# Graph attention layer on one core: half of q's placement copies made by GpSimd, and one tile's mask made earlier

### What does this kernel compute?

```python
# x: (4096, 128) f32, adj: (4096, 4096) int32, all weights 128 x 128 f32
q = (x @ Wq).reshape(N, HEADS, DH)          # N = 4096, HEADS = 2, DH = 64
k = (x @ Wk).reshape(N, HEADS, DH)
v = (x @ Wv).reshape(N, HEADS, DV)
scores = einsum('nhd,mhd->hnm', q * SCALE, k)
scores = where(adj[None, :, :] > 0, scores, NEG_INF)
attn = softmax(scores, axis=-1)
sat = einsum('hnm,mhd->nhd', attn, v).reshape(N, V_DIM)
out = concatenate([sat[:2048] @ weightr, sat[2048:] @ weightd], axis=0) + bias
x = layernorm(x + leaky_relu(out, negative_slope=0.01), axis=-1)
```

### What was edited?

SyncE now makes only the copies that move q across partitions (8 instead of 16). GpSimd makes the 8 that stay on their partitions, as tensor_copy, four of them before tile 1's adjacency load and four behind it, all before its first d_parts. SyncE's first transpose waits for both kinds of copy. The two mask halves of tile 1 are made by VectorE behind the last v split, ahead of the second head's four masked maxima, instead of behind them.

```diff
-        Q_COPIES = 16
+        Q_COPIES = 8
+        Q_SPANS = ((1, CH // 2), (CH // 2, CH))
@@ SyncE
-            for c, to in ((1, CH // 2), (CH // 2, CH)):
+            for c, to in Q_SPANS:
                 cols = slice(c * CHUNK, to * CHUNK)
                 for part, (ready, q_part) in enumerate(((hi_split, q_hi), (lo_split, q_lo))):
                     sp.wait_ge(ready, jobs.index(("q", None, to - STEP, STEP)) + 1)
-                    for half in range(2):
-                        for h in range(HEADS):
-                            sp.dma_start(q_part[half * DH:(half + 1) * DH, h, cols],
-                                         q_stage[h * DH:(h + 1) * DH, part, cols]).then_inc(q_placed, 16)
+                    for h in range(HEADS):
+                        sp.dma_start(q_part[(1 - h) * DH:(2 - h) * DH, h, cols],
+                                     q_stage[h * DH:(h + 1) * DH, part, cols]).then_inc(q_placed, 16)
+            sp.wait_ge(q_kept, Q_COPIES)
             sp.wait_ge(q_placed, 16 * Q_COPIES)
             send(0, 0, 0)
@@ GpSimd
-            pool.wait_ge(k_placed_second, 16 * 2)
-            load_first_adj(1)
+            pool.wait_ge(w_out_ready, 1)
+            kept = 0
+            for c, to in Q_SPANS:
+                if c > 1:
+                    pool.wait_ge(k_placed_second, 16 * 2)
+                    load_first_adj(1)
+                cols = slice(c * CHUNK, to * CHUNK)
+                for part, (ready, q_part) in enumerate(((hi_split, q_hi), (lo_split, q_lo))):
+                    pool.wait_ge(ready, jobs.index(("q", None, to - STEP, STEP)) + 1)
+                    for h in range(HEADS):
+                        if kept:
+                            pool.wait_ge(q_kept, kept)
+                        kept += 1
+                        own = slice(h * DH, (h + 1) * DH)
+                        nc.gpsimd.tensor_copy(q_part[own, h, cols], q_stage[own, part, cols]).then_inc(q_kept, 1)
+            pool.wait_ge(q_kept, Q_COPIES)
             upper_send(0, 0, 0)
             lower_send(0, 0, 0)
@@ VectorE
                     if n in (3, 4):
                         mask_half(0, 0, n - 3)
+                    elif n == len(jobs) - 1:
+                        for part in range(2):
+                            mask_half(1, 1, part)
...
             top_of(1, 1)
-
-            for part in range(2):
-                mask_half(1, 1, part)
@@ TensorE
             pe.wait_ge(q_placed, 16 * Q_COPIES)
+            pe.wait_ge(q_kept, Q_COPIES)
```

More of the change, by code:

```diff
@@ L132, in gnn_layer @@
         q_placed = sem("q_placed")
+        q_kept = sem("q_kept")
         masked = sem("masked")
```

### Where does the old version spend its time?

How to read it: one execution, slowest core, us unless ns; L and a number is a source line. 1 busy time by engine, 2 the same in 40 slices (tenths; PEclk the granted TensorE clock), 3 DMA queues, 4 the chain that set the end, 5 groups by cost and what they waited for, 6 DMA issues and landing times.

```text
span 628.8 us, 18297 instructions
## 1 busy us (share of the span) xinstructions
PE 586.7 (93%) x6530; PEld 438.3 (70%) x6530; DVE 548.9 (87%) x990; ACT 476.1 (76%) x631; POOL 453.5 (72%) x294
## 2 busy tenths in 40 slices
PE   6986999999999999999999999999999999999973
PEld 4454776777777777777777777777777777777762
DVE  4798999899999999999999999999999999999942
ACT  4556878787778787787778787877787887877771
POOL 1025877888778877787778777887778777887771
PEclk9998999999999999999999999999999999999997
DMA  8999999999999999999999999999999999999662
GB/s 184 210 213 204 185 181 187 175 177 180 189 175 176 185 187 178 172 183 186 181 175 183 181 188 175 175 179 190 176 175 183 185 183 173 183 179 186 119 126 60
DMA packets 285249, 111.39 MB, mean 177 GB/s; under 512 B 266800, under 2 KB 275760, under 8 KB 284720
## 3 DMA queue, kind: packets, MB, share of 16 engines
q1 hardware_dynamic: 276448, 77.61, 65.0%
q0 software_dynamic: 8784, 33.56, 33.9%
HBM read 69.73 MB, written 2.10 MB: 114 GB/s over the span
## 4 chain that ended last, share of the span: by engine, by line
PE 49%; issue 14%; ACT 12%; DVE 11%; DMA 7%; POOL 4%; DVEq 1%; POOLq 0%; SPq 0%; ACTq 0%
PE ps L664 18%; PE ps L674 14%; ACT rows L391 7%; PE ps L680 7%; DVE rows L507 5%; DMA dt_parts<-d_parts 5%; ACT p_hi L397 5%; PE ps L681 4%; DVE mask L494 3%; PE ps L709 3%; POOL resid L320 2%; DMA mask<-in_adj_dram 1%; POOL d_parts L307 1%; PE ps L755 1%; DMA x_rows<-in_x_dram 1%
## 5 line engine op out<-in xcount | busy, mean ns | idle before, releaser
L507 DVE CUSTOM_DVE_ANT_0 rows<-ps,mask 128x1024 f32<-128x1024 f32 x256 | 307.2, 1218 | 37.2 <-PE ps L674 27.8
L391 ACT ACTIVATE rows<-rows,shift,exp_scale 128x2048 f32<-128x2048 f32 x128 | 268.5, 2098 | 0.0
L307 POOL TENSOR_TENSOR d_parts<-rows,d_parts 128x2048 f16<-128x2048 f32 x64 | 262.3, 4098 | 1.8
L397 ACT CAST p_hi<-ps 128x1024 f16<-128x1024 f32 x128 | 129.0, 1008 | 58.9 <-PE ps L674 55.6
L518 DVE TENSOR_TENSOR p_lo<-ps,p_hi 128x1024 f16<-128x1024 f32 x128 | 155.9, 1218 | 16.0 <-ACT p_hi L397 15.7
L664 PE MATMUL ps<-k_split,q_hi 128*128 128x512 f16 x512 | 153.2, 381 | 11.4 <-DVE maxes L507 11.3
L302 POOL CAST d_parts<-rows 128x2048 f16<-128x2048 f32 x64 | 121.2, 1893 | 56.7 <-ACT rows L391 47.5
L664 PE MATMUL ps<-k_split,q_lo 128*128 128x512 f16 x512 | 152.7, 380 | 0.0
L674 PE MATMUL ps<-ident,rows 128*128 128x128 f32 x1024 | 136.9, 277 | 12.8 <-ACT rows L391 11.3
L674 PEld LDWEIGHTS ps<-ident,rows 128*128 128x128 f32 x1024 | 114.5, 141 | 47.2 <-issue 23.0
L680 PE MATMUL ps<-v_split,dt_parts 128*128 128x128 f16 x1024 | 103.8, 220 | 2.4 <-DMA dt_parts<-d_parts 2.4
(11 more groups left out here) (65 smaller groups left out, 441.1 us busy)
## 6 DMA issues: line engine op xcount, KB each, us to landing
x_cols<-in_adj_dram POOLq DMA_DIRECT2D x58, 512.0 KB, 6.7
mask<-in_adj_dram POOLq DMA_DIRECT2D x3, 1024.0 KB, 8.9
x_rows<-in_x_dram SPq DMA_DIRECT2D x4, 512.0 KB, 5.7
out_dram<-normed SPq DMA_DIRECT2D x32, 64.0 KB, 5.7
q_hi<-dt_parts SPq DMA_DIRECT2D x4, 256.0 KB, 11.7
q_lo<-dt_parts SPq DMA_DIRECT2D x4, 256.0 KB, 13.7
dt_parts<-d_parts SPq DMA_TRANSPOSE x64, 8.5
q_hi<-dt_parts SPq DMA_DIRECT2D x4, 192.0 KB, 5.2
```

The lines of the kernel that those rows point to most:

```text
L307: nc.gpsimd.tensor_tensor(d_parts[:, h, 1, :], rows[:, h, SEND_COLS], d_parts[:, h, 0, :], ALU.subtract)\
L391: nc.scalar.activation(rows[:, h, c], rows[:, h, c], ACT.Exp, bias=shift[:, h:h + 1], scale=exp_scale[:, :], accum_out=sums[:, par, h, par ...
L397: nc.scalar.copy(p_hi[:, s % 4, :], turned_probs).then_inc(hi_ready, 1)
L507: nc.vector.tensor_tensor_reduce(out=rows[:, h, c], in0=wide_scores(par), in1=mask[:, tile_par, c], scale=1.0, scalar=2 * MASKED, op0=ALU. ...
```

### How long did it take before?

| | before |
|---|---|
| median of 3 runs | 630.14 us (629.63 to 631.22) |
| profiled execution, its own time | 630.46 us |
| its span in the trace | 628.8 us |
| TensorE busy | 586.7 us (93%) |
| VectorE busy | 548.9 us (87%) |
| ScalarE busy | 476.1 us (76%) |
| GpSimd busy | 453.5 us (72%) |
| TensorE busy, 40 to 50 us | 6.11 of 10 us |
| TensorE busy, 50 to 60 us | 6.71 of 10 us, mean granted clock 0.83 |
| TensorE busy, 60 to 70 us | 9.99 of 10 us |

### What was expected?

TensorE, busy nearly all the time from about 60 us, bounds the kernel, so only the hand-over counts: VectorE's 2.4 us, the shorter gain, plus some half-clock time, about 2.9 us, giving 627.2 us, 8 times in 10 between 625.3 and 629.8.

### What happened to the run time?

The kernel now needs 0.53% more time.

The changed kernel took 635.23 us (median of 22 runs, 629.72 to 641.93) against 630.62 us before (22 runs, 629.1 to 634.24): ratio 1.0053, 95% interval 1.0037 to 1.0069. It is slower by half a per cent, and its runs spread over 12 us where those before spread over 5. The ratio leaves out the run of 641.93 us, a slow one; the other 21 spread over 8 us. The profiled execution took 636.89 us with a span of 634.4 us, 5.6 us above the 628.8 us of before.

A forecast was written before the change was run, and what follows sets the result against it.

The forecast's parts named there:

- That the halves, behind the last v split, meet an idle GpSimd and cost 1.4 us: VectorE in the hand-over from the head: tile 1's two mask halves, from 42.0 us, cost 1.4 us instead of 3.88.
- That tile 0's second maxima come 1.4 us later, off the path: VectorE, behind the moved mask halves: the cost set against the gains, a 1.4 us delay said to be off the path.
- That GpSimd's copies end near 40 us, before its first cast: GpSimd in the head: eight copies, at most 1.9 us each, need some 13 us from 26 us on.
- That the first transpose starts 4 us sooner, and GpSimd, which waited 4.83 us for it, gains as much: SyncE's queue: with 1.8 MB less to move, the first transpose starts near 49.5 us instead of 53.76; GpSimd gains as much.
- That VectorE gains 2.4 us, and some of the half-clock stretch behind TensorE's idle time: Hand-over to tile 1's scores: the shorter of two gains, 2.4 us, plus some half-clock time, passes on: about 2.9 us.
- The rival: Slow copies or late adjacency rows stall VectorE ahead of four maxima, first cast slips: about 632 us; slower by over 0.3%, 0.08.

### Why was the prediction wrong?

The forecast was 627.2 us, faster, with a range from 625.3 to 629.8 us; the kernel took 635.23 us, 0.53% slower than before.

**The main cause.** The two mask halves of tile 1 were moved ahead of four masked maxima, to a place where their input wasn't there yet and where GpSimd was about to start. VectorE waited 2.18 us for tile 1's rows, until 44.29 us; GpSimd's first cast had begun at 43.61 us, and the halves took 6.21 us instead of 1.3, each ending some 0.55 us after the GpSimd instruction that it met. The four maxima behind them began at 50.43 instead of 41.92 us, and TensorE idled 9.88 us. With the mask move alone the kernel took 636.08 us (ratio 1.0072); with the copies alone 630.97 (0.9996). With the whole change but GpSimd's cast held until the masks were made, the halves took 1.29 us and the kernel 632.25 us; with the whole change but tile 1's rows loaded 7 us sooner, which takes away the wait and the collision, 630.35 us. So by the medians the collision is worth 3.0 us, and the late rows with the rest 1.9 us; the two overlap, their intervals are some 3 us wide, and holding the cast had a cost of its own, as the first transpose then landed at 64.9 us instead of 56.8.

**That the halves, behind the last v split, meet an idle GpSimd and cost 1.4 us.** This step failed. The prediction took the time at which VectorE would be ready, 42.0 us, and not the time at which the input would be there, although it had the numbers: landing before at 42.8 us, issue some 0.6 us later, hence 43.4 us, the very moment of GpSimd's first cast. The issue came in fact 1.3 us later and the rows were in at 44.29 us. It had itself read the collision of the same two operations in the trace before (3.27 us instead of 0.69), and then priced the new place as free of it. The Trainium skill, page "SBUF — State Buffer", section "Who interferes with whom", says that a VectorE instruction in a two-port mode and a GpSimd instruction hold a shared port pair in turn, the second one blocked until the first is through. The trace agrees: in the changed kernel the half that began 0.68 us after the cast ended 0.54 us after it, and where a half began 0.03 us ahead of the cast, the cast took 2.41 us instead of 1.89.

**That tile 0's second maxima come 1.4 us later, off the path.** They came 8.5 us later, and they were on the path: tile 1's scores stand behind them on VectorE, and TensorE could make no further scores until they were taken.

**That GpSimd's copies end near 40 us, before its first cast.** Right: they ended at 41.1 us, 1.46 to 1.89 us each, and the cast started at 43.61 us, against 43.43 before. Copies of 64 partitions, 2048 columns and f16 took as long as the cast of 128 partitions from f32, as assumed.

**That the first transpose starts 4 us sooner, and GpSimd, which waited 4.83 us for it, gains as much.** The first part was right (50.06 instead of 53.76 us in the changed kernel, 49.59 with the copies alone), the second wrong. With the copies alone the third cast of GpSimd began at 63.50 us, against 63.59 before. The transpose was issued beside the load of tile 2's rows, which GpSimd issues at 49.4 us, and took 13.8 us to land; in the changed kernel, whose load was late, it took 6.7 us; with tile 1's rows early and tile 2's load in two parts, the second issued at 54.21 us, it took 17.3 us, and the kernel 635.98 us. The prediction took q's copies for what the transpose waited for; they were what it was issued behind, but not what it landed behind. And in the kernel before, the chain of waits from 51 to 70 us went through TensorE and ScalarE and not through this transpose, so GpSimd's wait for it was not time that the kernel was sure to gain.

**That VectorE gains 2.4 us, and some of the half-clock stretch behind TensorE's idle time.** Even where the halves ran free, with tile 1's rows loaded early, VectorE took tile 1's first scores only 0.27 us sooner (50.29 against 50.56 us). TensorE's idle stretch moved from behind the maxima (3.46 us) to ahead of them (2.69 us), its half clock (1.2 GHz) with it, and VectorE waited 1.8 us for scores. There the kernel took 630.35 us, a ratio of 0.9994 (0.9966 to 1.0021): no gain that can be told.

**The rival.** The prediction's slower case, GpSimd's copies near 2.7 us each or adjacency rows landing near 46 us, for about 632 us, had the right mechanism in its stall of the in-order VectorE, and asked for too late a landing; it left the collision out. 44.3 us was enough, because the cast starts at 43.6 us. It should have had far more than a chance of 0.08.

**Given back later.** Tile 1's first scores were taken 7.6 us later than before, and the span ended 5.6 us later. Some 2 us came back by GpSimd's third cast, which is 5.6 us later. The first transpose landed at 56.8 us, ahead of its users, and the 4.83 us that GpSimd waited for it before are gone; that this gave the 2 us back is likely, but no run isolates it.

### What carries over to other kernels?

Before an instruction is moved forward in an in-order engine, write down when its last input lands in the new place, and which instruction of the engine that it collides with is running then; the time at which its own engine is free is not enough. When a transfer is issued sooner, look at what else is on the DMA engines at the new time, and judge it by its landing. An early slot ahead of work that others wait for costs its whole stall, while the old slot behind that work cost only the collision.

### What did the runs show of the hardware?

- A DMA transpose from SBUF to SBUF (256 B packets) lands 6.7 us after its issue when nothing runs beside it, and 13.1 to 13.8 us after it when a 1 MB load of adjacency rows, in 8 KB packets from GpSimd's queue, is issued within half a microsecond of it; with that load in two halves, the second issued 4.5 us after the transpose, 17.3 us. The Trainium skill, page "DMA: Bandwidth & Descriptors", section "Queues, rings and completion order", says that a DMA engine takes turns between its queues packet by packet. The trace agrees in the one stretch shown, 46 packets of each kind in 2 us, which gave the load 0.38 MB and the transpose 0.01 MB.
- Two VectorE mask halves of 128x2048 bf16 took 1.29 us free, 2.99 us where one of them met a GpSimd cast, 3.88 us where one met the end of a subtraction and 6.21 us where one met a cast and the other a subtraction. The GpSimd instruction was lengthened too: the cast 2.41 us instead of 1.89, the subtraction 4.37 instead of 4.08.
- Halving q's copies on SyncE's queue emptied the DMA engines (from 48 to 50 us they moved nothing with the copies alone, 227 GB/s before) without any gain in time: the transpose that had waited for the copies was issued 4.2 us sooner, beside a load, and landed at 63.4 us instead of 63.5.
